# Matrix products of ones at thirteen places, tile counts of 23 and 39, later q halves and split pads in a two-layer attention and expert kernel

## The diff under test

- `keep_warm(n)` issues n products of a 128x128 block of ones with 512 columns of ones, in bfloat16, into `ps_d`; nothing reads them. They stand at 6 places in layer 0 (70 products) and 7 in layer 1 (144). The first of layer 1 follows a wait for the last tile's result of layer 0.
- The tile loops work 23 and 39 tiles in place of 24 and 40; the last round of 8 slots is written out with 7.
- In layer 1 the second batch's high and low halves of q are made at step -5 in place of -13.
- Four of the eight pads are issued from SP, four stay on ACT. In layer 0 the fourth batch's bias and the second batch's scatters stand at other steps, and PE's first wait is for the ones and no longer for the identity.

```diff
-FT = [-(-((TOKENS * c + E * (P - 1)) // P) // SLOTS) * SLOTS for c in CHOICES]
+TILES = [(TOKENS * c + E * (P - 1)) // P for c in CHOICES]
+FT = [-(-n // SLOTS) * SLOTS for n in TILES]
...
+    (0, 1): {"scatter1": 41, "scatter2": 41, "scatter3": 41},
...
-    (0, 3): {"weigh2": 48, "sums": 48, "den": 49, "widen": 49, "rden": 50, "output": 51, "stats2": 51.2, "normalise2": 52,
...
+    (0, 3): {"bias": 39, "weigh2": 48, "sums": 48, "den": 49, "widen": 49, "rden": 50, "output": 51, "stats2": 51.2,
...
+    (1, 1): {"high": -5, "low": -5},
...
-KEYS_SPREAD_AT = [[-18, -18], [51.7, 52.3]]
+KEYS_SPREAD_AT = [[-18, -17.9], [51.7, 52.3]]
...
+WARM = {(0, -31): 12, (0, -17.95): 8, (0, -15): 5, (0, LAST + 13.9): 3, (0, LAST + 17.5): 4, (0, LAST + 23): 38,
+        (1, -31): 20, (1, -19.9): 16, (1, -12.5): 12, (1, LAST + 13.9): 5, (1, LAST + 15.9): 16, (1, LAST + 17.9): 13, (1, LAST + 23): 62}
...
-            body(0, True)
-            with eng.Fori(1, FT[l] // SLOTS) as r:
-                body(r, False)
+            body(0, True, SLOTS)
+            with eng.Fori(1, FT[l] // SLOTS - 1) as r:
+                body(r, False, SLOTS)
+            body(FT[l] // SLOTS - 1, False, TILES[l] - FT[l] + SLOTS)
...
+            def pad_rows(l):
+
+                sp.wait_ge(pad_ok, l + 1)
+                sp.wait_ge(ld_pad, 16)
+                _, offsets = nc.values_load_multi_w_load_instructions(
+                    pad_at[l][0:1, E // 2:E], engines=(mybir.EngineType.SP,), min_val=0, max_val=(DUMMY - 1) * P * PAY,
+                    skip_runtime_bounds_check_because="no expert has more rows than there are tokens")
+                for at in offsets:
+                    sp.dma_start(routed[l].rearrange("k c -> (k c)")[bass.ds(at, P * PAY)].rearrange("(p c) -> p c", p=P), pad[:, :]).then_inc(padded[l], 16)
...
-                    pad_at[l][0:1, :], engines=(mybir.EngineType.Activation,), min_val=0, max_val=(DUMMY - 1) * P * PAY,
+                    pad_at[l][0:1, 0:E // 2], engines=(mybir.EngineType.Activation,), min_val=0, max_val=(DUMMY - 1) * P * PAY,
...
-                for e in range(E):
-                    at = offsets[e]
+                for at in offsets:
...
+                pad_rows(l)
                 load_tiles(l)
                 load_results(l)
...
-                up(SLOTS - 1, FT[l])
-                for i in range(SLOTS - LAG_DOWN, SLOTS):
-                    down(i, FT[l] - SLOTS + i + 1, False)
-
-            pe.wait_ge(ld_id, 16)
+                up((TILES[l] - 1) % SLOTS, TILES[l])
+                for j in range(TILES[l] - LAG_DOWN, TILES[l]):
+                    down(j % SLOTS, j + 1, False)
+
+            def keep_warm(n):
+
+                for _ in range(n):
+                    nc.tensor.matmul(ps_d[:, :], ones16[:, :], bcast(ones16[:, :], 1, TPB), start=True, stop=True)
+
+            pe.wait_ge(s_const, 1)
             for l in range(LAYERS):
                 n0 = NB * l
+                if l:
+                    pe.wait_ge(f_y[0], TILES[0])
...
+                    if (l, k) in WARM:
+                        keep_warm(WARM[l, k])
```

More of the change, by code:

```diff
@@ L92 @@
 PLACED = {
+    (0, 1): {"scatter1": 41, "scatter2": 41, "scatter3": 41},
     (0, 2): {"router": 48.2, "route_exp": 49.2, "ranks": 50.1, "scatter0": 50.5, "scatter1": 51.5, "scatter2": 51.5, "scatter3": 51.5, "choose": 49.2,
              "slots": 50.2},
-    (0, 3): {"weigh2": 48, "sums": 48, "den": 49, "widen": 49, "rden": 50, "output": 51, "stats2": 51.2, "normalise2": 52,
-             "turn2": 52, "router": 53, "route_exp": 53, "ranks": 54, "scatter0": 55, "scatter1": 55, "scatter2": 55, "scatter3": 55,
-             "recip": 49, "attend": 50, "residual": 51, "choose": 53, "slots": 55, "copy_turn2": 52, "power2": 51.2, "second_copy": 52},
+    (0, 3): {"bias": 39, "weigh2": 48, "sums": 48, "den": 49, "widen": 49, "rden": 50, "output": 51, "stats2": 51.2,
+             "normalise2": 52, "turn2": 52, "router": 53, "route_exp": 53, "ranks": 54, "scatter0": 55, "scatter1": 55, "scatter2": 55,
+             "scatter3": 55, "recip": 49, "attend": 50, "residual": 51, "choose": 53, "slots": 55, "copy_turn2": 52, "power2": 51.2,
+             "second_copy": 52},
+    (1, 1): {"high": -5, "low": -5},
     (1, 2): {"router": 48.2, "route_exp": 49.2, "ranks": 50.1, "scatter0": 50.5, "scatter1": 51.5, "scatter2": 51.5, "scatter3": 51.5, "choose": 49.2,
@@ L130 @@
 STEPS = sorted({*range(NB * NS), *KEYS_AT, *KEYS_SPLIT_AT, *BLOCKS_AT, *ODD_BLOCKS_AT, SET_UP_AT, MASK_AT, AUG_AT,
-                TOTALS_AT, *(k for at in VALUES_AT + VALUES_TAKEN_AT + KEYS_SPREAD_AT + EVEN_KEYS_AT + ODD_KEYS_AT for k in at), *(NS * b + k for b in range(NB) for k in MAX_AT),
+                TOTALS_AT, *(k for _, k in WARM), *(k for at in VALUES_AT + VALUES_TAKEN_AT + KEYS_SPREAD_AT + EVEN_KEYS_AT + ODD_KEYS_AT for k in at), *(NS * b + k for b in range(NB) for k in MAX_AT),
                 *(place(l, b, stage) for l in range(LAYERS) for b in range(NB) for stage in AT)})
@@ L365, in spread_q, with body @@
                             sp.dma_start(qs[n % 3][rows:rows + 32, g, :].bitcast(F32), qhl[half][32 * g:32 * g + 32, :].bitcast(F32)).then_inc(qspread[n % 3][g], 16)
+            def pad_rows(l):
[6 more added lines that the diff above has]
+                    sp.dma_start(routed[l].rearrange("k c -> (k c)")[bass.ds(at, P * PAY)].rearrange("(p c) -> p c", p=P), pad[:, :]).then_inc(padded[l], 16)
             def load_tiles(l):
                 sp.wait_ge(meta_ok, l + 1)
-                def body(r, first):
+                def body(r, first, n):
                     def offsets(row, last):
@@ L390, in body @@
                         sp.wait_ge(padded[l], 16 * (E + 1))
-                    for i in range(SLOTS):
+                    for i in range(n):
                         if not first:
@@ L403, in load_results @@
                 for i in range(SHORT):
-                    sp.wait_ge(f_put[l][i], 16 * (FT[l] // SHORT))
+                    sp.wait_ge(f_put[l][i], 16 * len(range(i, TILES[l], SHORT)))
                 for b in range(NB):
@@ L640, in tiles_act @@
                 rounds(act, l, body)
-                (tanh if l else relu)(l, SLOTS - 1, FT[l], False)
+                (tanh if l else relu)(l, (TILES[l] - 1) % SLOTS, TILES[l], False)
             for l in range(LAYERS):
@@ L740, in front @@
             def front(n):
+                if n == 0:
+                    pe.wait_ge(ld_id, 16)
                 pe.wait_ge(nrm_ok, n + 1)
@@ L1226, in tiles_dve @@
                 if l:
-                    hidden(SLOTS - 1, FT[l], False)
-                for i in range(SLOTS - LAG_OUT, SLOTS):
-                    finish(i, FT[l] - SLOTS + i + 1, 16 * (FT[l] // SHORT - 1))
+                    hidden((TILES[l] - 1) % SLOTS, TILES[l], False)
+                for j in range(TILES[l] - LAG_OUT, TILES[l]):
+                    finish(j % SLOTS, j + 1, 16 * (j // SHORT))
             def add_results(l, b):
```

## The program it belongs to

```python
# x: 4 x 512 x 128, context: 4 x 77 x 128, 16 heads of 8
x = x + tanh(g_xattn[0]) * cross_attention_with_rope(layernorm(x), ctx)
x = x + tanh(g_ffn[0]) * top1_of_8_experts_relu(layernorm(x))      # 128 -> 256 -> 128
x = x + tanh(g_xattn[1]) * cross_attention_with_mask(layernorm(x), ctx)
x = x + tanh(g_ffn[1]) * top2_of_8_experts_silu(x)                 # 128 -> 256 -> 128
# attention: softmax(q k / sqrt(8)) v, then @ Wo + bo
```

## Baseline

| | |
|---|---|
| time, median of 3 runs | 445.02 us (444.83 to 449.38) |
| the profiled execution's own time | 446.02 us |
| its span, first to last instruction | 444.2 us |
| mean granted clock of TensorE | 0.839 |
| PE busy | 307.1 us (69%) |
| DVE busy | 264.0 us (59%) |
| POOL busy | 152.1 us (34%) |
| ACT busy | 138.8 us (31%) |

### Profiler output for the unedited kernel

One profiled execution on the slowest core, in us unless ns is written; L12 is line 12 of the kernel. 1 busy time (PEld: TensorE's weight loads), 2 busy tenths in 40 slices (PEclk: granted clock), 3 DMA queues, 4 the chain that ended last, 5 costly groups with the idle time before them and its releaser, 6 DMA issues.

```text
span 444.2 us, 7010 instructions
## 1 busy us (share of the span) xinstructions
PE 307.1 (69%) x1932; PEld 222.0 (50%) x1932; DVE 264.0 (59%) x916; ACT 138.8 (31%) x302; POOL 152.1 (34%) x172
## 2 busy tenths in 40 slices
PE   2458999998975086841467999999732099898920
PEld 2236556455455075731256565664321089888910
DVE  2759667784568444643367758766457047666724
ACT  2312255444423033410102463444400034333400
POOL 3211111224424325661102012055755516555640
PEclk9867699998988579995566999999955589999975
DMA  7435031300000589813231213001011599999708
GB/s 257 146 72 137 1 91 29 73 7 18 13 13 25 146 271 286 270 53 95 65 84 42 59 37 90 6 26 36 24 37 50 154 296 292 318 286 304 264 15 278
DMA packets 39997, 52.93 MB, mean 119 GB/s; under 512 B 7177, under 2 KB 24334, under 8 KB 39968
## 3 DMA queue, kind: packets, MB, share of 16 engines
q1 hardware_dynamic: 33648, 45.03, 34.9%
q0 software_dynamic: 3584, 6.36, 4.1%
q10 hardware_dynamic: 2736, 1.20, 1.0%
HBM read 35.58 MB, written 9.64 MB: 102 GB/s over the span
## 4 chain that ended last, share of the span: by engine, by line
PE 20%; DVE 9%; DMA 8%; SPq 6%; issue 4%; POOL 2%; ACT 1%; POOLq 0%; DVEq 0%; ACTq 0%
DMA xt<-routed 5%; PE ps_a L756 2%; PE ps_s L776 2%; PE ps_a L757 2%; PE ps_n L791 2%; PE ps_t L731 2%; SPq L365 2%; PE ps_s L777 2%; PE ps_s L847 2%; PE ps_d L791 2%; POOL routed L468 2%; DMA probs<-expert_out 1%; SPq L380 1%; PE ps_a L807 1%; DVE pay L1009 1%
## 5 line engine op out<-in xcount | busy, mean ns | idle before, releaser
L486 POOL DMA_INDIRECT expert_out<-yo,rows_at x64 | 63.0, 984 | 66.8 <-DVE yo L1208 49.5
L552 ACT ACTIVATE probs<-ps_s 103x512 f32<-103x512 f32 (+1 forms) x96 | 56.4, 597 | 57.1 <-PE ps_s L777 55.9
L468 POOL DMA_INDIRECT routed<-pay,slot x48 | 48.4, 1008 | 58.9 <-DVE slot L1161 48.2
L1054 DVE TENSOR_REDUCE negm<-ps_a 128x4 f32<-128x308 f32 x128 | 55.1, 470 | 19.4 <-PE ps_a L757 18.0
L776 PE MATMUL ps_s<-qs,ks 128*103 128x512 f32 (+1 forms) x96 | 46.4, 483 | 2.0 <-ACT augT L545 1.2
L757 PE MATMUL ps_a<-ks,qs 128*128 128x308 f32 x128 | 42.8, 372 | 5.8 <-DVE negm L1054 5.6
L444 POOL TENSOR_SCALAR ve<-mv 128x4 f32<-128x4 f32 x16 | 4.0, 250 | 110.6 <-DVE mv L1004 110.6
L777 PE MATMUL ps_s<-augT,aug 128*103 128x512 f32 (+1 forms) x96 | 39.6, 412 | 0.0
L757 PEld LDWEIGHTS ps_a<-ks,qs 128*128 128x128 f32 x128 | 28.8, 226 | 15.3 <-DVE negm L1054 6.5
L864 PE MATMUL ps_a<-cst,xt 128*128 128x128 f32 x32 | 11.1, 349 | 34.7 <-DMA xt<-routed 34.3
L847 PE MATMUL ps_s<-xT,probs 128*128 128x128 f32 x208 | 31.2, 292 | 0.0
(11 more groups left out here) (168 smaller groups left out, 640.8 us busy)
## 6 DMA issues: line engine op xcount, KB each, us to landing
probs<-f_in SPq DMA_DIRECT2D x40, 384.0 KB, 3.4
qs<-qhl SPq DMA_DIRECT2D x128, 64.0 KB, 2.0
probs<-f_in SPq DMA_DIRECT2D x24, 321.0 KB, 3.3
xt<-routed SPq DMA_DIRECT2D x32, 65.0 KB, 3.4
probs<-routed SPq DMA_DIRECT2D x32, 65.0 KB, 3.6
yin<-expert_out SPq DMA_DIRECT2D x8, 256.0 KB, 4.3
routed<-pad ACTq DMA_DIRECT2D x18, 65.0 KB, 3.0
x<-x_in SPq DMA_DIRECT2D x4, 256.0 KB, 7.8
```

Of the source, the lines that this page charges most:

```text
L468: pool.indirect_dma_start(out=routed[l], out_offset=bass.IndirectOffsetOnAxis(ap=slot[c][:, t:t + 1], axis=0), in_=pay[c][:, t, :], in_off ...
L486: pool.indirect_dma_start(out=expert_out[l], out_offset=bass.IndirectOffsetOnAxis(ap=rows_at[i % SHORT][:, :], axis=0), in_=yo[i % SHORT][ ...
L552: nc.scalar.activation(probs[n % 2][0:KSIZE[j], s, :], ps_s[(NS * n + s) % SCORE_BANKS][0:KSIZE[j], :], ACT.Exp, scale=SCALE).then_inc(exp ...
L1054: nc.vector.tensor_reduce(negm[:, i, g * HPG:(g + 1) * HPG], a[:, 0:GK].rearrange("p (h k) -> p h k", h=HPG), AX.X, ALU.max, negate=True). ...
```

## Expected

The prediction took DMA to bound the tile loops, with PE's speed counting only at the openings and in the chain to the scatter. Its terms summed to about 20 us, 18 to 19 expected: 426 us, range 417 to 435.

## Timing with the edit

Change in run time: -4.5%.

| | kernel before | changed kernel |
|---|---|---|
| time, median | 447.2 us (444.83 to 450.37, 4 runs) | 428.1 us (425.35 to 436.37, 4 runs) |
| ratio | | 0.955, 95% interval 0.946 to 0.964 |
| the profiled execution's own time, span, clock | 446.02, 444.2 us, 0.839 | 436.37, 434.4 us, 0.903 |

Medians take in every execution, while the ratios leave out those over 1.5% above the fastest of their kernel.

A forecast was written before the change was run, and what follows sets the result against it.

The forecast's parts named there:

- Tiles: Tile loops of both layers: one tile less in each, at 1.56 us a tile in layer 1; two save about 3.3 us.
- Making the q halves later, so that the maxima go first: Layer 1's opening: DVE makes the second batch's maxima before its low half, which waits for copies; saves about 4.5 us.
- Clock held up by the products: Openings and ends of both layers: PE's work runs faster; 5 us at the ends, 3 and 2 to 3 at the openings.
- layer 0's opening: Start of layer 0, clock at 0.78 while DVE is busy 10.48 of 12 us: only 2 to 3 us come back.
- each layer's end: Output products, 0.91 us at full and 2.09 at half speed, with transposes and router: about 2.5 us a layer end.
- layer 1's opening: First transposes, projection and first scores of layer 1 run at half clock; lifting it gives another 3 us.
- the 92 us that the prediction gives the products at half clock: All 214 added products, about 0.43 us each at half clock: 92 us at half, under 45 at full.
- Pads on two queues: Layer 0's wait for the tiles: issuing pads on two queues shortens it by 1.5 us.
- The forecast way to the other side: Bursts don't lift the clock, products delay openings and ends, other gains are eaten: near 450 us; slower by over 1%: 0.03.

## Afterwards

### Why the prediction was right, and which of its terms were not

The prediction said 426 us, 417 to 435, faster; the changed kernel took 428.1 us against 447.2. The main cause is no single change but four together, of which the clock is the largest, and undoing each alone shows its share: without the products of ones the kernel took 438.3 us where the changed one took 431.2 (7.1 us); with layer 0's bias and scatters and the pads put back, 433.9 against 428.8 us (5.1 us); with the second batch's q halves early again, 434.6 against 431.2 us (3.4 us); with 24 and 40 tiles again, 433.9 against 431.2 us (2.7 us). Together 18.3 us of a measured gain of 19.1, 17.0 and 14.8 us in three comparisons. For the q halves and the tiles the intervals of the ratios overlap with the changed kernel's, so the time alone does not show them; the q halves are shown by the stretch they shorten.

- **Tiles, forecast 3.3 us** (two tiles at 1.56 us are 3.1). Near: 2.7 us in time, with overlapping intervals, and 1.9 us in layer 1's loop. The loop moves its data at a DMA share of 0.96, and that a tile costs the loop's pace fits this, but is not shown to better than a us or two: another kernel with 39 tiles needed 70.6 us for the loop, as long as the one with 40 (70.7 us).
- **Making the q halves later, so that the maxima go first, forecast 4.5 us.** Right in mechanism and nearly in size: 3.4 us in time, 5.2 us in the stretch from layer 1's first transposes to its first score (29.7 us with the halves early, 24.5 without). DVE had waited 6.4 us for ACT, which waited for the copies of the first batch.
- **Clock held up by the products, forecast 10 to 11 us: 2 to 3 in layer 0's opening, 3 in layer 1's, 2.5 at each layer's end.** The mechanism is right, the size was 7.1 us, and the forecast was too high in layer 1's opening and at layer 0's end, and a little at layer 1's. Layer 0's opening gave 2.7 to 3.3 us to its first score (2 to 3 forecast). Layer 1's opening, forecast at 3 us, gave nothing to its first score: 24.5 us with all products and with none, because 12 products stand ahead of the maxima and the clock has fallen again behind a later wait of 2.0 us, so that the first scores take 0.43 us each as before. Of the 2.5 us at layer 1's end I had counted the output products, 2.09 us at half clock before; they took 2.08 us after. What was gained there, 2.1 us, is behind them: from the last router transposes to the ranks 7.8 us without products and 5.7 us with them. At layer 0's end the output products did get faster (1.2 us with products, 2.1 without), but only 0.6 to 0.7 us of the way from the last score to the router's transposes came of it, and nothing behind: the ranks follow 4.9 us later with and without. (Half of the 92 us that the prediction gives the products at half clock is 46 us, not under 45; nothing hangs on it.)
- **Pads on two queues, forecast 1.5 us for layer 0's wait for the tiles.** This step failed. That wait got 0.4 to 0.5 us shorter, which single traces can't tell from nothing: it took 17.8 us in the changed kernel and 17.5 us in the kernel with the products alone, whose pads were all on one queue. The same change also moved POOL's addition of the fourth batch's bias and the second batch's scatters, and I had put both at nothing: beside one such scatter and that addition DVE's four operations on the third batch's rows took 2.98 us, without them 1.12 us, on the chain to the last batch. With pads, bias and scatters put back 5.1 us are lost, 1.9 us of them there. Another 1.8 us lie before the tiles of both layers, but 1.1 of these are 13 products that met a half clock in that trace and held the ranks; 1.4 us stay open.
- **Adding up.** The forecast took the terms as independent. The products alone on the kernel before gave 441.9 against 443.7 us, a ratio of 0.997 (0.993 to 1.001), and not 7. In the profiled execution of that kernel, the slowest of its 13, the opening of layer 1 got 1.2 us longer with its products and not shorter, and the wait for layer 1's tiles got 0.5 us shorter where the products bring 1.9 us in the changed kernel. These two would be 2.6 of the missing 5.3 us; they rest on single traces, and the rest was not settled. The other three parts gave 9.9 us together in the kernel without products, so the products are worth more beside them than alone.
- **The forecast way to the other side,** that short bursts do not lift the clock, did not happen, but its weaker form did: in a version with more waits filled the 13 products behind layer 1's router met a half clock, took 5.5 us and not 3.0, and held the ranks behind them.

The clock was overestimated by 3 to 4 us, and pads, bias and scatters were underestimated by 3.6; that these cancelled is luck, and without it the total would not have come out within about 2 us.

### What to carry to other kernels

Filling a wait of TensorE pays only where real work on the critical path stands right behind it: 100 products ahead of tile loops that a DMA paces gave at most 2 us of time, and the 48 of an opening that DVE paces brought its first score no earlier, while 29 around the router brought layer 1's ranks 2 us forward. Fit the number of products to the wait, at the clock that they will meet: 16 at full clock left 1.9 us of it, behind which the clock fell, and 13 that met the half clock took 5.5 us and not 3.0 and delayed what they were to help. And before pricing a reordering, look at what runs beside it on the engine that shares a resource: the largest surprise here was a scatter and an addition on POOL that together lengthened four DVE operations from 1.12 to 2.98 us. A gain of 2 or 3 us in a kernel whose own executions lie 13 us apart needs more than six runs of each, or a stretch of the trace that holds still.

### What the runs showed of the hardware

- **One wait, two outcomes.** The changed kernel with the same wait of 2.00 us of PE kept a granted clock of 1.00 behind it in one profiled execution and sat at 0.50 to 0.54 for 8 us in another, which made layer 0's scores 76.4 or 83.9 us long. Of twelve traces with that wait, of several versions, the clock fell behind it in seven. Over 16 executions of the changed kernel the times ran from 425.4 to 438.7 us. The Trainium skill, "TensorE: Matmul & The Clock Gate", section "What's actually happening", says that throttled is the default state, that activity releases it, and that how much work runs at the low clock varies from run to run because the monitoring does not start with the kernel; this trace agrees as far as the outcomes differ for one and the same wait.
- **DVE beside POOL.** DVE's four operations (each reads 128x128 in SBUF and two values a partition) took 1.11 to 1.12 us alone, 2.08 us while POOL added two 128x512 operands in SBUF (1.28 us), 1.11 to 1.34 us beside a scatter issued by POOL (1.1 to 1.2 us), and 2.98 us beside a scatter with the addition right behind it. In the last case one of the four operations took 2.20 us and ended 0.08 us after the addition, and the others took 0.34 us each as ever. The Trainium skill, "SBUF — State Buffer", section "SBUF: two separate sides", calls the pair of ports that VectorE and GpSimd share an exclusive lock: of a GpSimd operation and a VectorE operation of the kinds that need this pair, whichever starts first has it for the whole instruction, and the other fully blocks. The trace agrees in that a single DVE operation stood until the addition was over; it does not show whether these DVE operations are of such a kind, and by the rows the one that stood had started 0.84 us before the addition, during the scatter.
